# The layers of a group moved one stretch earlier in a fused embedding, interaction and MLP kernel

**Profile.** How to read it: one execution, slowest core, us unless ns; L and a number is a source line. 1 busy time by engine, 2 the same in 40 slices (tenths; PEclk the granted TensorE clock), 3 DMA queues, 4 the chain that set the end, 5 groups by cost and what they waited for, 6 DMA issues and landing times.

```text
span 382.2 us, 13200 instructions
## 1 busy us (share of the span) xinstructions
PE 335.4 (88%) x6088; PEld 301.5 (79%) x6088; DVE 184.2 (48%) x90; ACT 124.8 (33%) x215; POOL 259.7 (68%) x275
## 2 busy tenths in 40 slices
PE   0788867686799899999799999999999999999995
PEld 0778757676788789889788898889888898888774
DVE  3899990337442297227532497227824396200000
ACT  2343441242223341334233341324222343324211
POOL 4877877777777777777777777777777777760200
PEclk9999995799899999999899999999999999999999
DMA  7766536944422445126421445125432533250400
GB/s 203 174 166 175 147 80 163 283 153 121 117 73 57 156 114 138 51 58 203 132 73 50 157 122 130 57 57 196 109 101 56 190 82 82 92 175 22 161 17 0
DMA packets 31460, 44.86 MB, mean 117 GB/s; under 512 B 17843, under 2 KB 23219, under 8 KB 31406
## 3 DMA queue, kind: packets, MB, share of 16 engines
q1 hardware_dynamic: 22038, 26.32, 22.9%
q0 software_dynamic: 8576, 17.44, 17.2%
q10 hardware_dynamic: 792, 0.26, 0.4%
HBM read 33.50 MB, written 10.49 MB: 115 GB/s over the span
## 4 chain that ended last, share of the span: by engine, by line
PE 56%; POOL 28%; issue 10%; DMA 3%; DVE 2%; ACT 1%; ACTq 0%; DVEq 0%
POOL rows L324 27%; PE look_ps L354 20%; PE mid_ps L392 10%; PE layer_ps L410 10%; PE layer_ps L419 7%; PE mid_ps L366 5%; PE layer_ps L407 3%; DVE match L523 2%; POOL extra L335 2%; DMA rows<-in_table,index 1%; DMA index<-in_index 1%; PE layer_ps L427 1%; ACT hidden L602 0%; ACT hidden L596 0%; ACTq L216 0%
## 5 line engine op out<-in xcount | busy, mean ns | idle before, releaser
L324 POOL DMA_INDIRECT rows<-in_table,index x256 | 248.2, 970 | 81.8 <-issue 75.0
L523 DVE TENSOR_TENSOR match<-look_ids,row_number_ps 125x2048 fp32r<-125x2048 int16 x76 | 172.6, 2286 | 141.5 <-PE look_ps L354 135.4
L354 PE MATMUL look_ps<-match,table_high 125*128 125x256 f32 x608 | 159.9, 299 | 19.3 <-DVE table_low L531 17.5
L354 PE MATMUL look_ps<-match,table_low 125*128 125x256 f32 x608 | 153.7, 289 | 0.0
L354 PEld LDWEIGHTS look_ps<-match,table_high 125*128 125x128 f32 x608 | 120.7, 198 | 24.0 <-issue 14.3
L354 PEld LDWEIGHTS look_ps<-match,table_low 125*128 125x128 f32 x608 | 120.8, 199 | 0.2 <-issue 0.2
L392 PEld LDWEIGHTS mid_ps<-turned 128*32 128x32 f32 x4096 | 46.3, 111 | 18.1 <-issue 14.5
L392 PE MATMUL mid_ps<-turned 128*32 128x27 f32 x4096 | 55.5, 197 | 4.9 <-ACT turned L580 1.5
L366 PE MATMUL mid_ps<-identity,rows 128*128 128x128 f32 x256 | 42.1, 289 | 16.6 <-DMA rows<-in_table,index 14.0
L565 ACT COPY turned<-look_ps 128x512 f32<-128x512 f32 (+1 forms) x40 | 31.8, 795 | 71.7 <-PE look_ps L354 71.7
L576 ACT COPY turned<-mid_ps 128x512 f32<-128x512 f32 x64 | 42.7, 673 | 26.2 <-PE mid_ps L366 25.8
(11 more groups left out here) (25 smaller groups left out, 52.1 us busy)
## 6 DMA issues: line engine op xcount, KB each, us to landing
scratch<-grams SPq DMA_DIRECT2D x8, 864.0 KB, 3.8
look_ids<-in_look_rows SPq DMA_DIRECT2D x40, 128.0 KB
rows<-in_table,index POOLq DMA_INDIRECT x256
scratch<-grams SPq DMA_DIRECT2D x8, 416.0 KB, 5.1
pairs<-scratch SPq DMA_DIRECT2D x88, 29.2 KB
grams<-in_table SPq DMA_DIRECT2D x4, 448.0 KB
pairs<-in_table SPq DMA_DIRECT2D x3, 448.0 KB
hidden<-in_table SPq DMA_DIRECT2D x3, 448.0 KB
```

What stands on the lines that cost most here:

```text
L324: pool.indirect_dma_start(out=rows[j % 2][:, at, :], out_offset=None, in_=tables[GATHERED[at]], in_offset=bass.IndirectOffsetOnAxis(ap=ind ...
L354: last = nc.tensor.matmul(look_ps[pair % 2][:, r % 2, :], part[0:table_rows, r, c, :], match[number % 2][0:table_rows, c, :], start=(c == ...
L523: nc.vector.tensor_tensor(match[number % 2][0:table_rows], look_ids[b][0:table_rows, r % 2].unsqueeze(1).broadcast_to(shape), row_number_p ...
```

**Timings so far.**

| what | before |
|---|---|
| time, median of 3 runs | 382.77 us (382.53 to 384.87) |
| profiled execution, its time and span | 384.17 us, span 382.2 us |
| TensorE matmul busy | 335.4 us (88%) |
| GpSimd busy, gathers x256 | 259.7 us (68%); each 970 ns, in most of the span one every 1.25 us |
| VectorE, ScalarE busy | 184.2 us, 124.8 us |
| chain that ended last | TensorE 56%, GpSimd 28%, issue 10%, DMA 3% |
| TensorE waits for gathered rows | 14.0 us in 8 waits, of these 11.4 between 48 and 120 us |
| GpSimd waits for turns | 2.7 us in 9 waits |
| one turn; layer 1 of one quarter of the outputs | 0.59 us or 0.44 us; 0.43 + 1.30 us |
| granted TensorE clock | 0.97 on average; 0.81 between 60 and 90 us |

**Computes.**

```python
e = stack([tbl_k[ids[:, k]] for k in range(26)], axis=1)         # 2048 x 26 x 128
combined = concatenate([dense[:, None, :], e], axis=1)           # 2048 x 27 x 128
inter = einsum('bnd,bmd->bnm', combined, combined)[:, triu_i, triu_j]   # 351 products a sample
h = concatenate([dense, inter, dense], axis=1)
h = maximum(h @ W_top1 + b_top1, 0)      # 607 -> 512, "layer 1"
h = maximum(h @ W_top2 + b_top2, 0)      # 512 -> 256, "layer 2"
y = h @ W_top3                           # 256 -> 1,   "layer 3"
```

**Change tried.** In a stretch g the layers 1 and 2 of group g-1 stand among the last turns and looks ahead, and its layer 3 stands in the next stretch behind the first gram step. So a group's layers 1 and 2 run one stretch earlier, and the look comes ahead of the turn within each step. In the last stretch the layers 1 of group 6 stand among its turns and grams. ScalarE's order follows, the sum of two weights on VectorE moves, and a store of y moves into the loop. No instruction of arithmetic is added or removed.

```diff
 # TensorE
             for g in range(1, groups - 1):
...
                 gram(g - 1, 0)
-                turn(g, 0)
                 look(g, 6)
                 if g >= 2:
-                    layer1(g - 2, 0)
-                    layer1(g - 2, 1)
+                    layer3(g - 2)
+                turn(g, 0)
                 gram(g - 1, 1)
-                turn(g, 1)
                 look(g, 7)
-                if g >= 2:
-                    layer1(g - 2, 2)
-                    layer1(g - 2, 3)
+                turn(g, 1)
                 gram(g - 1, 2)
-                turn(g, 2)
                 look(g, 8)
-                if g >= 2:
-                    layer2(g - 2)
+                turn(g, 2)
                 gram(g - 1, 3)
-                turn(g, 3)
-                if g in EXTRA:
-                    turn_extra(g)
-                else:
+                if g not in EXTRA:
                     look(g, 9)
-                if g >= 2:
-                    layer3(g - 2)
-                turn(g, 4)
+                turn(g, 3)
                 look(g + 1, 0)
+                if g in EXTRA:
+                    turn_extra(g)
                 look(g + 1, 1)
-                turn(g, 5)
+                turn(g, 4)
                 look(g + 1, 2)
-                turn(g, 6)
                 look(g + 1, 3)
-                turn(g, 7)
+                turn(g, 5)
                 look(g + 1, 4)
+                layer1(g - 1, 0)
+                layer1(g - 1, 1)
+                turn(g, 6)
+                layer1(g - 1, 2)
+                layer1(g - 1, 3)
                 look(g + 1, 5)
+                turn(g, 7)
+                layer2(g - 1)
 # the last stretch, new order behind its last look:
+            gram(g, 0)
+            turn(g, 4)
+            turn(g, 5)
+            gram(g, 1)
+            layer1(g - 1, 0)
+            turn(g, 6)
+            layer1(g - 1, 1)
+            turn(g, 7)
+            gram(g, 2)
+            layer1(g - 1, 2)
+            gram(g, 3)
+            layer1(g - 1, 3)
+            layer2(g - 1)
+            layer3(g - 1)
+            for o in range(L1):
+                layer1(g, o)
+            layer2(g)
+            layer3(g)
```

More of the change, by code:

```diff
@@ L184, in mid_order @@
             yield from (("turn", 0, k) for k in range(5, TURNS))
-            for g in range(1, groups):
+            for g in range(1, groups - 1):
                 for k in range(STEPS):
@@ L190, in mid_order @@
                     yield "extra", g, 0
[L191 to L196, removed]
+                yield from (("turn", g, k) for k in range(STEPS, TURNS))
+            g = groups - 1
+            for k in range(STEPS):
+                yield "gram", g - 1, k
+                yield "turn", g, k
+            yield from (("gram", g, 0), ("turn", g, 4), ("turn", g, 5), ("gram", g, 1))
+            yield from (("turn", g, 6), ("turn", g, 7), ("gram", g, 2), ("gram", g, 3))
         mid_place = {step: number for number, step in enumerate(mid_order())}
@@ L294, in _ @@
                     load_look_ids(g + 1, 4)
-                if g >= 2 and g + 1 < groups:
+                if g >= 2:
                     store_y(g - 2)
@@ L300, in _ @@
             repack(groups - 1)
-            store_y(groups - 3)
             store_y(groups - 2)
@@ L447, in _ @@
             for g in range(1, groups - 1):
-                if g == 2:
+                gram(g - 1, 0)
+                look(g, 6)
+                if g >= 2:
+                    layer3(g - 2)
+                turn(g, 0)
+                gram(g - 1, 1)
+                look(g, 7)
+                turn(g, 1)
+                gram(g - 1, 2)
+                look(g, 8)
+                turn(g, 2)
+                gram(g - 1, 3)
+                if g not in EXTRA:
+                    look(g, 9)
+                turn(g, 3)
+                look(g + 1, 0)
+                if g in EXTRA:
+                    turn_extra(g)
+                look(g + 1, 1)
+                turn(g, 4)
+                look(g + 1, 2)
+                look(g + 1, 3)
+                turn(g, 5)
+                look(g + 1, 4)
+                if g == 1:
                     pe.wait_ge(dense_rest_in, 16)
@@ L451, in _ @@
                     pe.wait_ge(weights_in, WEIGHT_DMAS)
-                gram(g - 1, 0)
-                turn(g, 0)
-                look(g, 6)
-                if g >= 2:
-                    layer1(g - 2, 0)
-                    layer1(g - 2, 1)
-                gram(g - 1, 1)
-                turn(g, 1)
-                look(g, 7)
-                if g >= 2:
-                    layer1(g - 2, 2)
-                    layer1(g - 2, 3)
-                gram(g - 1, 2)
-                turn(g, 2)
@@ L466, in _ @@
-                look(g, 8)
-                if g >= 2:
-                    layer2(g - 2)
-                gram(g - 1, 3)
-                turn(g, 3)
-                if g in EXTRA:
-                    turn_extra(g)
-                else:
-                    look(g, 9)
-                if g >= 2:
-                    layer3(g - 2)
-                turn(g, 4)
-                look(g + 1, 0)
-                look(g + 1, 1)
-                turn(g, 5)
-                look(g + 1, 2)
+                layer1(g - 1, 0)
@@ L482, in _ @@
+                layer1(g - 1, 1)
                 turn(g, 6)
-                look(g + 1, 3)
+                layer1(g - 1, 2)
+                layer1(g - 1, 3)
+                look(g + 1, 5)
                 turn(g, 7)
-                look(g + 1, 4)
-                look(g + 1, 5)
+                layer2(g - 1)
             g = groups - 1
-            for k in range(STEPS):
+            gram(g - 1, 0)
+            look(g, 6)
+            layer3(g - 2)
+            turn(g, 0)
+            for k in range(1, STEPS):
@@ L490, in _ @@
                 gram(g - 1, k)
+                look(g, AHEAD + k)
                 turn(g, k)
-                look(g, AHEAD + k)
-            layer1(g - 2, 0)
-            layer1(g - 2, 1)
             gram(g, 0)
-            layer1(g - 2, 2)
-            gram(g, 1)
             turn(g, 4)
             turn(g, 5)
+            gram(g, 1)
+            layer1(g - 1, 0)
             turn(g, 6)
+            layer1(g - 1, 1)
             turn(g, 7)
-            layer1(g - 2, 3)
             gram(g, 2)
-            layer2(g - 2)
+            layer1(g - 1, 2)
@@ L547, in _ @@
                 matches(1, r)
-            dve.wait_ge(w1_dense_in, 2 * 16)
-            nc.vector.tensor_tensor(w1_dense_sum[:], w1_dense_sum[:], w1_dense_second, ALU.add).then_inc(weights_summed, 1)
             for g in range(2, groups):
@@ L552, in _ @@
                     matches(g, r)
+                    if g == 2 and r == 1:
+                        dve.wait_ge(w1_dense_in, 2 * 16)
+                        nc.vector.tensor_tensor(w1_dense_sum[:], w1_dense_sum[:], w1_dense_second,
+                                                ALU.add).then_inc(weights_summed, 1)
         @block.scalar
@@ L634, in _ @@
             for g in range(1, groups - 1):
-                if g == 2:
-                    act.wait_ge(weights_summed, 1)
-                    act.wait_ge(weights_in, WEIGHT_DMAS)
+                if g >= 2:
+                    relu2(g - 2)
                 take_gram(g - 1, 0)
+                if g >= 2:
+                    copy_y(g - 2)
                 take_turned(g, 0)
-                if g >= 2:
-                    relu1(g - 2, 0)
                 take_gram(g - 1, 1)
+                take_look(g, 3)
                 take_turned(g, 1)
-                take_look(g, 3)
-                if g >= 2:
-                    relu1(g - 2, 1)
                 take_gram(g - 1, 2)
                 take_turned(g, 2)
-                if g >= 2:
-                    relu2(g - 2)
                 take_gram(g - 1, 3)
-                take_turned(g, 3)
                 if g in EXTRA:
+                    take_look(g, 4)
+                    take_turned(g, 3)
                     take_extra(g)
-                take_look(g, 4)
-                if g >= 2:
-                    copy_y(g - 2)
+                else:
+                    take_look(g, 4)
+                    take_turned(g, 3)
+                take_look(g + 1, 0)
                 take_turned(g, 4)
-                take_look(g + 1, 0)
-                take_turned(g, 5)
                 if g == 1:
@@ L663, in _ @@
                 put_dense(g)
+                take_look(g + 1, 1)
+                take_turned(g, 5)
+                if g == 1:
+                    act.wait_ge(weights_summed, 1)
+                    act.wait_ge(weights_in, WEIGHT_DMAS)
+                relu1(g - 1, 0)
                 take_turned(g, 6)
-                take_look(g + 1, 1)
+                relu1(g - 1, 1)
+                take_look(g + 1, 2)
                 take_turned(g, 7)
-                take_look(g + 1, 2)
             g = groups - 1
+            relu2(g - 2)
             take_gram(g - 1, 0)
+            copy_y(g - 2)
```

(22 more changed lines are left out.)

**After the run.** Change in run time: +12.2%.

| what | before | after |
|---|---|---|
| time, median | 382.87 us (4 runs, 382.53 to 384.87) | 430.0 us (4 runs, 428.09 to 431.81) |
| ratio to before | | 1.122, 95% interval 1.115 to 1.129 |
| profiled execution, its span | 382.2 us | 426.1 us |
| TensorE matmul busy | 335.4 us | 348.8 us |
| TensorE not busy (span less busy) | 46.8 us | 77.3 us |

The kernel became 12% slower. The same matmuls are issued, yet TensorE is busy 13.4 us longer, and idle 30.5 us longer; the two make up the 43.9 us of span.

A forecast was written before the change was run, and what follows sets the result against it. Each stretch was taken as a loop bound by the grams' trip through DRAM, 48.2 us; five stretches reach 355 us, the last adds 72, giving 427, less a few microseconds of early gather waits: 424 us, range 408 to 434.

The forecast's parts named there:

- A new wait on TensorE costs in full: On TensorE around the change, almost never idle: removing a wait gains little, while a new wait adds its whole length.
- The round trip takes 19.7 us: From the end of a group's last gram step until its pairs are back from the scratch: 19.7 us.
- TensorE stands still 7 to 8 us in every stretch: Ahead of layer 1, looks and turns fill 11 to 13 us of the trip; TensorE idles the other 7 to 8.
- Layer 1 behind the wait takes its usual 6.9 us: Layer 1 after the pairs land was counted at 6.9 us, within 13.5 us for everything behind the trip.
- The gram steps with their turns and looks take 15.0 us once the layers have left: Gram 0 to gram 3 of a stretch: 25.7 us before, less 6.9 of layer 1 and 3.5 of layer 2, given as 15.0.
- A stretch takes 48.2 us; the last takes 72 us: Stretch loop: 15.0, trip 19.7, 13.5 behind it, against 42.7 us before; last stretch: 15.7, 19.7, 9.7, about 12, 15.4.
- The early gather waits absorb a few microseconds, so 424 rather than 427: In the first half, paced by gathers, existing waits may take up a few microseconds, lowering the sum from 427 to 424.
- The changed order has no price of its own: The prediction's sum holds no separate term for the new places of looks, turns and layers.
- The other side, 376 us, if the trip hides: Trip shortens enough to hide, 10.7 us of layers fill first-half waits, tail shorter: 376 us; faster by over 1%, chance 0.04.

**Why the prediction was right, and where its steps were off.**

Main cause: the change puts layer 1 of a group 12 to 15 us of TensorE work behind that group's last gram step, while the grams need 16.3 to 18.4 us to come back from DRAM (copy 0.5, write to the scratch 4.4 to 6.2, eleven loads issued one after another in 8.6 to 9.0, the twelfth landing 2.2 us after its issue began). TensorE stands still for 2.2 to 6.3 us in each of six stretches and twice more in the last one, 32.9 us by the trace, and runs many of the matmuls behind seven of the eight waits at half speed, 15.1 us more of busy time for layer 1. With layer 1 reading pairs that had landed long before, in five of the eight groups, the kernel took 399.3 instead of 430.0 us; with eight of the twelve loads left out it took 391.5 us; with the changed order but each layer one stretch later, and the last stretch as before the change, 387.6 us, beside 383.9 for the kernel before, measured with it.

The forecast was 424 us, range 408 to 434, slower with a chance of 0.93. The measured 430.0 us lies in the range, and the mechanism named, TensorE waiting for the trip of the grams in every stretch, is the one that the runs showed. That the sum came out within a microsecond of the measured span is in part luck: several of its terms were wrong and cancelled. Step by step:

- *A new wait on TensorE costs in full, since TensorE is almost never idle around the change.* Held. Idle time grew by 30.5 us: the pairs' 32.9, and 7.2 more ahead of gram steps, less some 11 of gather waits (14.0 to 3.2 us) which the slower pace swallowed.
- *The round trip takes 19.7 us.* Too long. After the change the trips of stretches 2 to 6 took 18.4, 17.0, 16.3, 17.0 and 17.9 us, on average 17.3. One stretch of the trace of before was taken for all, in which the twelve issues took 10.2 us; in stretch 6 of the kernel after they took 9.35. And the 2.2 us of the last landing were added behind the twelfth issue, while they run from its start: 0.7 us counted twice.
- *TensorE stands still 7 to 8 us in every stretch.* This step missed in size. The waits were 4.2, 6.3, 4.6, 2.7, 2.2 and 4.1 us: the trip was shorter, and the looks, turns and their own small waits in the gap took 12.2 us in stretch 2, 13.8 in stretch 6 and 14.8 in stretch 5, where 11 to 13 were forecast.
- *Layer 1 behind the wait takes its usual 6.9 us.* This step missed too, and made up for the one above. The first two quarters of the outputs behind the wait took 5.3 instead of 3.5 us in stretch 2 and 6.3 in stretch 6, at a granted clock of 0.70 and 0.59. With filler matmuls in the wait layer 1 took 69.4 us in all instead of 81.2, and the kernel 420.1 us. The Trainium skill, page "TensorE: Matmul & The Clock Gate", section "HAM oscillation — how this bites in real kernels", describes a loop whose waits for DMA let the array fall back to half clock at every tile; the trace agrees behind five of the six waits in stretches 1 to 6, with 1.9 to 2.8 us lost each time, and not behind the shortest, of 2.23 us, where the two quarters took 3.7 us.
- *The gram steps with their turns and looks take 15.0 us once the layers have left.* The working's own terms, 25.7 less 6.9 less 3.5, give 15.3. Measured were 15.2 to 16.4 us, on average 15.5.
- *A stretch takes 48.2 us; the last takes 72 us.* 47.8 and 74.5. The loop was rightly cut into a part bound by the trip and a part bound by TensorE, and the wrong sizes cancelled: on average 15.5 us to the last gram step, 17.3 for the trip and 14.9 behind it, where 15.0, 19.7 and 13.5 had been added up. In the last stretch the two trips took 16.7 and 12.0 us (forecast 19.7 and 12), the work between them 12.6 (9.7) and the last layers 17.3 (15.4).
- *The early gather waits absorb a few microseconds, so 424 rather than 427.* The span was 426.1, close to the 427 without this discount: the sum ran along the round trip, from the first pairs on, and in the chain of waits of the kernel after the last piece that is a gather ends at 69.85 us, ahead of the first trip. The runs' times stand 2 us above their spans, which the forecast had left out as well.
- *The changed order has no price of its own.* Nothing was said of it. It has one: with each layer one stretch later and the last stretch as before the change, so that no pairs are waited for, the kernel still took 387.6 us against 383.9 (ratio 1.011), about 4 us.
- *The other side, 376 us, if the trip hides.* The run with eight of the twelve loads left out comes nearest: one wait of 4.2 us is left, ahead of the last layer 1, and 391.5 us remain. The shorter tail that 376 us counted on did not come: this run's last stretch took 69.5 us, against 65.7 before the change, with that wait, slow matmuls behind it and one gram step that stood still for 3.5 us, and it began 2.6 us later than before. So the move did not pay even with the main cause gone.

**What to carry to other kernels.**

When work is moved closer to what it depends on, price the dependence from end to end before the move: here copy, store, issues in a row and landing, read from one stretch of the timeline, against the work that will stand in between. Where the gap is shorter, the difference is lost in every turn of the loop, and on TensorE a wait can be paid a second time in the matmuls behind it: here 32.9 us of waits brought 15.1 us of slower layer 1. If such a move is wanted, shorten the trip first. Leaving out eight of the twelve loads removed every wait in the loop, but it leaves out data. The last group shows a way that keeps them, in the kernel before and after alike: its twelve loads are issued from three queues, four from each. In the kernel after, its last issue begins 3.6 us behind the first (402.82 to 406.44) instead of 8.6, and the whole trip takes 12.0 us (396.8 to 408.8) instead of 16.3 to 18.4. SyncE's and ScalarE's issues, from the timeline:

```profile
402.82 3.14 SPq L218 DMA_DIRECT2D pairs<-scratch  x4
...
404.84 2.37 ACTq L218 DMA_DIRECT2D pairs<-scratch  x3
```

What the same split would do for the other groups, whose stretches keep ScalarE and GpSimd busy, no run shows.

**What the runs showed of the hardware.**

- The granted TensorE clock behind a standstill was not the same each time. Behind waits of 6.25 and 4.12 us it was 0.70 and 0.59 over the next 5.6 and 6.4 us, behind one of 2.74 us 0.73, and behind one of 2.23 us 1.00. Chain and windows of the kernel after, stretches 4 and 5:

```profile
240.37 0.70 PE layer_ps L408 x2
241.07 1.64 PE layer_ps L411 x6
...
242.71 0.85 PE layer_ps L408 x2
243.56 2.22 PE layer_ps L411 x6
...
287.89 0.70 PE layer_ps L408 x2
288.59 1.30 PE layer_ps L411 x6
289.89 0.43 PE layer_ps L408 x2
290.32 1.30 PE layer_ps L411 x6
```

```profile
240.40:246.70 6.30, 6.30 (x23) 0.73 0.47 137
...
287.90:294.00 6.10, 6.10 (x30) 1.00 0.45 124
```

- In stretch 4, behind the wait of 2.74 us, the first quarter took 2.34 us and the second 3.07 us, where 1.73 is usual: most of the slow matmuls came after TensorE had been at work again. With filler matmuls in the waits the same two quarters took 3.7 us together instead of 5.4. So this wait was paid for at half speed too.
- A strided load of 29.2 KB occupied SyncE's queue for 0.73 us at its issue (median of 88) and landed 2.2 us after that issue began. The Trainium skill, page "DMA: Bandwidth & Descriptors", section "Anatomy of one DMA — SWDGE (gpsimd) path", puts the fixed part of a transfer, there on GpSimd's path, at about 2 us; the landing from SyncE agrees with it here. With twelve loads in a row the last issue began 8.6 us behind the first.
